# A two-layer decoder: the operations of an attention element in another order

### What does this kernel compute?

```python
def _L0_xattn_ref(query, key, value, Wq, bq, Wk, bk, Wv, bv, Wo, bo):
    q = (query @ Wq.T + bq).reshape(B, Lq, HEADS, HEAD_DIM).transpose(0, 2, 1, 3)
    k = (key @ Wk.T + bk).reshape(B, Lk, HEADS, HEAD_DIM).transpose(0, 2, 1, 3)
    v = (value @ Wv.T + bv).reshape(B, Lk, HEADS, HEAD_DIM).transpose(0, 2, 1, 3)
    energy = jnp.einsum('bhqd,bhkd->bhqk', q, k) / jnp.sqrt(jnp.float32(E))
    attn = jax.nn.softmax(energy, axis=-1)
    out = jnp.einsum('bhqk,bhkd->bhqd', attn, v)
    out = out.transpose(0, 2, 1, 3).reshape(B, Lq, E)
    return out @ Wo.T + bo
...
x = x + _L0_attn_ref(_layernorm(x, axis=-1), ...)
x = x + _L0_xattn_ref(_layernorm(x, axis=-1), ctx_1024, ctx_1024, ...)
x = x + _L0_ffn_ref(_layernorm(x, axis=-1), ...)
...  # layer 1 the same way, with a retention and another feed-forward
```

### Which lines change?

The list of each engine is put in another order, with the waits that go with it. The third of the keys projected at the iteration's beginning is the second (`project_k(1)`), and the first and third stand together at its end; the value thirds come in the order 2, 1, 0; `score(0, 1)` and `score(0, 2)` of the next element stand in this iteration, the first of them right behind `turned_score(7)`; and score groups that stood right behind one another are partly set apart. No operation is added or removed. The core of the diff on TensorE, with the other engines' lines that matter:

```diff
@@ sync: the load of a later element's context
-                            sp.wait_ge(S["v_ready1"], b + 1)
+                            sp.wait_ge(S["v_ready0"], b + 1)
@@ tensor: beginning of an element
                     if live(local, 0):
-                        if live(local, -1):
-                            pe.wait_ge(S["max_done32"], b)
...
+                        pe.wait_ge(S["max_done02"], b + 1)
                         score(0, 0, h, DOUBLES[1])
...
                     if live(local, 0):
-                        pe.wait_ge(S["max_done01"], b + 1)
-                        score(0, 2, h, DOUBLES[0])
+                        if live(local, -1):
+                            pe.wait_ge(S["max_done30"], b)
+                        score(1, 0, h, DOUBLES[0])
                         fill(local)
+                    if live(local, 1, 2):
+                        if live(local, 0):
+                            pe.wait_ge(S["max_done00"], b + 1)
+                        project_k(1, 1 - h, 2)
...
-                    if live(local, 1, 2):
-                        project_k(0, 1 - h, 3)
...
@@ tensor: end of an element, behind turned_score(7)
-                    if live(local, 0):
-                        pe.wait_ge(S["max_done10"], b + 1)
-                        score(2, 2, h, DOUBLES[0])
+                    if live(local, 1):
+                        if live(local, 0):
+                            pe.wait_ge(S["max_done31"], b + 1)
+                        keys_placed(pe, 0, 0, b + 2)
+                        keys_placed(pe, 0, 1, b + 2)
+                        keys_placed(pe, 0, 2, b + 2)
+                        pe.wait_ge(S["q_stack"], b + 2)
+                        score(0, 1, 1 - h, DOUBLES[0])
                     if live(local, 2, 2):
                         if live(local, 0):
-                            pe.wait_ge(S["max_done31"], b + 1)
+                            pe.wait_ge(S["max_done32"], b + 1)
                         pe.wait_ge(S[f"ctx_in{h}"], ctx_loads(layer, it, h, 2))
-                        project_k(1, h, 2)
-                        project_k(2, h, 3)
+                        project_k(0, h, 3)
+                        project_k(2, h, 2)
                     if live(local, 0):
+                        pe.wait_ge(S["max_parts1"], b + 1)
+                        pe.wait_ge(S["rows_done0"], b + 1)
+                        turn_max(1)
+                        if live(local, 1):
+                            pe.wait_ge(S["max_done01"], b + 2)
+                        score(2, 2, h, DOUBLES[0])
...
                         turned_score(0, h)
-                        pe.wait_ge(S["max_parts1"], b + 1)
-                        turn_max(1)
-                        pe.wait_ge(S["max_done22"], b + 1)
-                        score(3, 0, h, DOUBLES[0])
+                    if live(local, 1):
                         if live(local, 2):
                             pe.wait_ge(S["k_done2"], b + 3)
-                        score(3, 2, h, DOUBLES[1])
+                        score(0, 2, 1 - h, DOUBLES[1])
...
                         turned_score(1, h)
-                    if live(local, 1):
-                        if live(local, 0):
-                            pe.wait_ge(S["max_done30"], b + 1)
-                        keys_placed(pe, 0, 0, b + 2)
-                        keys_placed(pe, 0, 1, b + 2)
-                        keys_placed(pe, 0, 2, b + 2)
-                        pe.wait_ge(S["q_stack"], b + 2)
...
-                        score(0, 1, 1 - h, DOUBLES[0])
+                        pe.wait_ge(S["max_done22"], b + 1)
+                        score(3, 0, h, DOUBLES[0])
@@ scalar: end of an element
                     if live(local, 2, 2):
-                        if live(local, 1):
-                            act.wait_ge(S["k_part2"], b + 2)
-                        act.wait_ge(S["k_ready1"], b + 3)
-                        copy_k(1, 2)
+                        act.wait_ge(S["k_ready0"], b + 3)
+                        copy_k(0, 3)
                         act.wait_ge(S["k_ready2"], b + 3)
-                        copy_k(2, 3)
+                        copy_k(2, 2)
@@ gpsimd: the split of a later element's keys
-                        pool.wait_ge(S["k_done0"], b + 3)
+                        pool.wait_ge(S["k_done1"], b + 3)
                         first_part(b + 2)
```

More of the change, by code:

```diff
@@ L605, in element @@
                     if live(local, 0):
-                        if live(local, -1):
-                            pe.wait_ge(S["max_done32"], b)
-                        if peeled(local, 0):
-                            pe.wait_ge(S["k_done2"], b + 2)
+                        pe.wait_ge(S["max_done02"], b + 1)
                         score(0, 0, h, DOUBLES[1])
@@ L617, in element @@
                     if peeled(local, B):
-                        pe.wait_ge(S["max_done30"], b)
+                        for j in range(KC):
+                            pe.wait_ge(S[f"max_done3{j}"], b)
                         project_out(0)
[L620 to L624, removed]
                     if live(local, 0):
-                        pe.wait_ge(S["max_done01"], b + 1)
-                        score(0, 2, h, DOUBLES[0])
+                        if live(local, -1):
+                            pe.wait_ge(S["max_done30"], b)
+                        score(1, 0, h, DOUBLES[0])
                         fill(local)
+                    if live(local, 1, 2):
+                        if live(local, 0):
+                            pe.wait_ge(S["max_done00"], b + 1)
+                        project_k(1, 1 - h, 2)
+                    if live(local, -2):
+                        pe.wait_ge(S["outs_done"], b - 1)
+                        if peeled(local, B - 1):
+                            pe.wait_ge(S["max_done00"], b + 1)
+                        spread_sums(3)
                     if live(local, -1):
-                        if live(local, -2):
-                            pe.wait_ge(S["outs_done"], b - 1)
                         if peeled(local, B):
@@ L640, in element @@
                     if peeled(local, B):
-                        pe.wait_ge(S["max_done32"], b)
                         project_out(1)
-                    if live(local, 0):
-                        pe.wait_ge(S["max_done02"], b + 1)
-                        score(1, 1, h, DOUBLES[0])
+                    if live(local, 0, 1):
+                        if live(local, 1):
+                            pe.wait_ge(S["k_done1"], b + 2)
+                        if peeled(local, 1):
+                            pe.wait_ge(S[f"ctx_in{h}"], ctx_loads(layer, it, h, 0))
+                        project_v(2, h, 2)
+                    if live(local, 0):
+                        keys_placed(pe, 1, 0, b + 1)
+                        keys_placed(pe, 1, 1, b + 1)
+                        keys_placed(pe, 1, 2, b + 1)
+                        pe.wait_ge(S["max_done10"], b + 1)
+                        score(2, 0, h, DOUBLES[0])
                         fill(local)
                     if live(local, 0, 1):
-                        pe.wait_ge(S["v_done0"], b + 1)
-                        project_v(2, h, 2)
-                    if live(local, -2):
-                        if live(local, 1):
[L652 to L657, removed]
+                        if live(local, -2):
+                            pe.wait_ge(S["fin_done"], b - 1)
+                        project_v(1, h, 3)
                     if live(local, -1):
@@ L662, in element @@
                         project_out(2)
+                    if live(local, 0):
+                        pe.wait_ge(S["max_done20"], b + 1)
+                        score(2, 1, h, DOUBLES[0])
+                        fill(local)
                     if live(local, 0, 1):
-                        pe.wait_ge(S["max_done11"], b + 1)
-                        project_v(1, h, 1)
-                    if live(local, 0):
[L667 to L671, removed]
+                        pe.wait_ge(S["v_done1"], b + 1)
+                        project_v(0, h, 3)
                     if live(local, -1):
@@ L678, in element @@
                     if live(local, 0):
[L679 to L685, removed]
+                        pe.wait_ge(S["max_done21"], b + 1)
+                        score(1, 2, h, DOUBLES[0])
                         fill(local)
-                        pe.wait_ge(S["max_done12"], b + 1)
-                        score(2, 1, h, DOUBLES[1])
+                        pe.wait_ge(S["v_done0"], b + 1)
+                        score(1, 1, h, DOUBLES[1])
                         fill(local)
@@ L695, in element @@
                     if live(local, 0):
-                        pe.wait_ge(S["max_done20"], b + 1)
-                        score(1, 0, h, DOUBLES[0])
+                        pe.wait_ge(S["max_done12"], b + 1)
+                        score(3, 1, h, DOUBLES[0])
                         fill(local)
```

(88 more changed lines are left out.)

### What did one profiled run look like?

How to read it: one execution, slowest core, us unless ns; L and a number is a source line. 1 busy time by engine, 2 the same in 40 slices (tenths; PEclk the granted TensorE clock), 3 DMA queues, 4 the chain that set the end, 5 groups by cost and what they waited for, 6 DMA issues and landing times.

```text
span 1816.8 us, 60418 instructions
## 1 busy us (share of the span) xinstructions
PE 1721.6 (95%) x25710; PEld 1220.0 (67%) x25710; DVE 1295.3 (71%) x2281; ACT 1197.0 (66%) x1782; POOL 871.8 (48%) x369
## 2 busy tenths in 40 slices
PE   8979999999999999998999979999999999999998
PEld 6846777777777777766444747777777777777765
DVE  6777777787887878773233477787887777777862
ACT  2237777777777777772333247777777777777763
POOL 3155556666666555520000356666665555566610
PEclk9989999999999999999899989999999999999999
DMA  3065555555555555530000065555555555555510
GB/s 95 1 156 143 140 135 135 135 143 149 143 144 139 146 144 142 135 99 1 0 0 34 2 163 138 139 146 148 143 140 143 145 144 139 135 135 135 146 54 21
DMA packets 80362, 207.91 MB, mean 114 GB/s; under 512 B 17576, under 2 KB 20656, under 8 KB 80048
## 3 DMA queue, kind: packets, MB, share of 16 engines
q1 hardware_dynamic: 80304, 207.07, 44.8%
HBM read 54.51 MB, written 0.92 MB: 31 GB/s over the span
## 4 chain that ended last, share of the span: by engine, by line
PE 45%; POOL 38%; ACT 10%; DVE 3%; issue 3%; POOLq 0%; ACTq 0%; DVEq 0%
POOL kT L1381 10%; POOL kroom L1389 10%; PE sums L548 10%; POOL kroom L1385 9%; POOL kroom L1377 9%; ACT kT L900 6%; PE turned L533 6%; PE ring L527 4%; PE ring L502 4%; PE ring L496 3%; PE sums L779 3%; ACT qstack L919 2%; PE turned L791 2%; DVE bankmax L1162 1%; PE turned L418 1%
## 5 line engine op out<-in xcount | busy, mean ns | idle before, releaser
L1162 DVE TENSOR_REDUCE bankmax<-ring 128x2 f32<-128x1000 f32 x768 | 894.6, 1197 | 242.0 <-PE ring L527 241.9
L913 ACT ACTIVATE pT<-turned 128x1344 f32<-128x1344 f32 x512 | 660.7, 1290 | 186.1 <-PE turned L533 177.4
L1377 POOL TENSOR_TENSOR kroom<-kT,w_zero 128x1500 bf16<-128x1500 f32 x64 | 171.9, 2686 | 520.3 <-ACT kT L900 520.3
L533 PEld LDWEIGHTS turned<-qstack,kstack 128*128 128x128 bf16 x6144 | 331.2, 98 | 116.0 <-issue 73.7
L533 PE MATMUL turned<-qstack,kstack 128*128 128x112 bf16 x6144 | 389.2, 213 | 11.9 <-ACT pT L913 11.5
L548 PE MATMUL sums<-pT,v 128*32 128x112 f32 x12288 | 347.1, 261 | 9.7 <-ACT qstack L919 5.5
L548 PEld LDWEIGHTS sums<-pT,v 128*32 128x32 f32 x12288 | 285.7, 110 | 87.6 <-issue 58.3
L527 PE MATMUL ring<-kstack,qstack 64*64 64x500 bf16 x3072 | 286.7, 395 | 36.7 <-DVE bankmax L1162 20.8
L919 ACT CAST qstack<-sums 2x224 bf16<-2x224 f32 (+1 forms) x512 | 171.3, 335 | 86.7 <-PE sums L540 83.7
L502 PE MATMUL ring<-w_c_wv,ctx_room 128*128 128x128 f32 x1488 | 211.2, 285 | 0.0
L1389 POOL TENSOR_TENSOR kroom<-kT,kroom 128x1500 bf16<-128x1500 f32 x64 | 194.4, 3038 | 9.2 <-POOL kroom L1385 0.5
(11 more groups left out here) (220 smaller groups left out, 1465.2 us busy)
## 6 DMA issues: line engine op xcount, KB each, us to landing
kstack<-kroom SPq DMA_DIRECT2D x768, 187.5 KB, 3.7
ctx_room<-ctxT_dram SPq DMA_DIRECT2D x64, 750.0 KB, 5.5
qall<-cT SPq DMA_DIRECT2D x12, 336.0 KB, 6.3
kroom<-m_w_dram SPq DMA_DIRECT2D x1, 1024.0 KB
ctx_room<-m_w_dram SPq DMA_DIRECT2D x1, 1024.0 KB
x<-xT_dram SPq DMA_DIRECT2D x2, 448.0 KB, 3.9
outT_dram<-x SPq DMA_DIRECT2D x4, 224.0 KB, 1.9
kroom<-f_w_dram SPq DMA_DIRECT2D x2, 256.0 KB, 3.3
```

The source lines that it names most:

```text
L533: r = mm(turned_scores[0:KW, kt // TPC, kt % TPC * UW:(kt % TPC + 1) * UW], kstack[:, h, u, AT[kt]:AT[kt] + KW], qstack[h][:, u, :, :], st ...
L913: nc.scalar.activation(pT[:, u].rearrange("p t q -> p (t q)").rearrange("p (j c) -> p j c", j=KC), turned_scores[0:KW, :, :TPC * UW], ACT. ...
L1162: V.tensor_reduce(bankmax[:, at:at + 2, j], ring[:, banks, :KCW], AX.X, ALU.max).then_inc(S[f"max_done{i}{j}"], 1)
L1377: G.tensor_tensor(kpart[0], kT[:], zero(KEYS), ALU.add).then_inc(S["k_part0"], 1)
```

### What were the times without the change?

| what | before |
|---|---|
| time, median of 3 runs | 1824.88 us (1823.93 to 1835.14) |
| the profiled execution: its own time, its span | 1818.61 us, 1816.8 us |
| busy in the span: PE, VectorE, ScalarE, GpSimd | 95%, 71%, 66%, 48% |
| chain that ended last: PE, POOL (GpSimd), ACT (ScalarE) | 45%, 38%, 10% |
| PE busy from 300 to 500 us (attention of layer 0) | 195.07 of 200 us, granted clock 1.00 |

### What did the forecast say?

The prediction took the loop through GpSimd's split as the bound, lengthened from 21.8 to about 25.8 us per element by a 14.0 us return; 1825 + 238 gave about 2063 us, between 2010 and 2115.

### Faster or slower?

Run time went up by 19.8%.

The kernel after takes 2184.38 us (median of 3 runs, 2177.24 to 2189.65) against 1824.88 us before: a ratio of 1.198, 95% interval 1.193 to 1.204, slower by 360 us, or 6.0 us for each of the 60 elements whose keys are made inside the loop. The forecast was 2063 us with a range up to 2115.

What follows compares the result with a forecast made beforehand.

Steps and rivals of the forecast that it cites:

- the loop through GpSimd: Chain of waits before the change: a loop through GpSimd's split, 21.84 us per element, paces the kernel, not TensorE (195 of 200 us busy).
- The return closes through the placed keys and the next element's first score: After the change: `score(0, 1)`, ahead of two key projections, needs all three key parts placed, the last landing after 3.7 us.
- The return from the split's end to the next split takes 14.0 us: Placement 3.7, TensorE 9.9 and 0.8 us to the split give 14.4, taken as 14.0 for sooner placement, instead of 10.0.
- 60 turns of 4.0 us, 238 us: Thirty elements in each of two layers, the loop going from 21.8 to about 25.8 us, add 238 us to 1825.
- Score groups set apart are worth nothing: On TensorE: separation saves a few tenths of a microsecond per element, worth nothing as TensorE no longer sets the pace.
- The strongest way to the other side: `score(0, 1)` does not wait for key placement; separated score groups save 0.3 us per element, about 1805 us; faster by over 1%: 0.04.

### Why the prediction had the right loop and the wrong size

**The main cause.** The change put the first score of the next element ahead of the key projections in TensorE's list. That score needs the next element's keys, which GpSimd splits and the DMA places, and its queries, which GpSimd spreads behind the split; and the key third that starts the next split ends 9.7 us of TensorE work behind the start of that score, even at full clock. So split, placement, TensorE's work and copy form one loop that must go round once per element: 27.8 us where the kernel before had 21.8. With the two next-element scores replaced by the same amount of work that needs neither input, and every engine in the new order, the kernel took 1800.87 us, 1.2% under the kernel before, in place of 2184.38. All of the slowdown is therefore that wait and what it brings, the lower clock behind it included.

**TensorE at 95% busy is not the bound; the loop through GpSimd is (right, by a small margin).** In the kernel before GpSimd was busy for 48% of the span, yet on 38% of the chain, and the busy shares show nothing of the loop. But TensorE's own work stood close behind it: with neither input waited for, TensorE had no idle time and GpSimd's splits came 21.20 us apart, against 21.75 in the kernel before (mean from the third split of a layer on).

**The return closes through the placed keys and the next element's first score (right, incomplete).** The chain after shows the placement (2.96 us) straight ahead of that score. The prediction named the keys alone; the spread queries are a second gate 1.35 us earlier (515.80 against 517.15 us). With the wait for the keys alone moved away, a pause of 2.77 us stayed and the kernel took 2021.89 us.

**The return from the split's end to the next split takes 14.0 us (wrong; here the step failed).** The prediction priced TensorE's part of the return at 9.9 us, by durations from a trace whose attention stages ran at a granted clock of 1.00, and left a slower clock as a remark without a number. In the turn of the kernel after from 502.35 to 530.18 us TensorE's part took 12.1 us, with 3.1 for the placement and 0.8 for the copy together 16.0. In the 5 us behind the pause the granted clock was 0.50, and what lies in them is on the loop: the two key thirds took 3.63 us there, and 1.87 us in the run that filled the pause with four matmuls of no use. There TensorE's part took 9.7 us at a granted clock of 1.00, so the work itself was priced well; the clock, put at nothing, is worth 2.5 us in such a turn (27.83 against 25.30 us).

**60 turns of 4.0 us, 238 us (too small by 122 us).** That turn is one of the dearest: over both layers the two key thirds took 3.4 us on average (3.0 to 3.6). From the third split of a layer on, the splits stood 21.75 us apart on average in the kernel before, 27.59 in the kernel after, and 25.89 with the pause filled. So the longer loop at full clock costs 4.1 us a turn, close to the 4.0 forecast, and the lower clock 1.7 us on top. On the whole, filling the pause brought the kernel to 2088.54 us, the ratio from 1.198 to 1.149, and 0.049 of 1825 us is 90 us. The other 270 us are the loop at full clock, some 240 us in 58 such turns, and some 30 us at the layers' beginnings and ends, which the forecast did not look at. For instance, from the second split to the third of the first layer it takes 27.5 us in the kernel before, 29.7 in the kernel after and 32.9 with the filled pause. What makes these places longer is not shown.

**Score groups set apart are worth nothing, since TensorE no longer sets the pace (fits, but no run has them alone).** In the kernel before TensorE waited 9.6 us for VectorE between 300 and 800 us; in the kernel after it waited for nothing but the keys there, and the loop set the time all the same. With both inputs out of the way the whole new order ran 1.2% faster, and TensorE's idle time went from 4.9 to 0.0 us in 200; what part of that the score groups have is not shown.

**The strongest way to the other side**, 1805 us if the placed keys were not what the score waits for, did not come about: TensorE waited for them once per element, 4.5 us on average. That the kernel with both inputs out of the way took 1800.87 us is no support for it: that kernel got there because its scores read other inputs.

What stays open: whether this order can be had without the wait, for instance with the split spread over two engines or started an element earlier, was not tried. Putting the next element's first score, `score(0, 1)`, back to the iteration's end alone is not enough: the kernel took 2015.14 us, since the second one, `score(0, 2)`, then waits for the keys and `score(0, 1)` for a pair of banks.

### What carries over to other kernels?

Before an operation is moved in a software pipeline, follow each of its inputs back until the path meets the operation's own list again, and add up one turn. Here an operation that stands a few places earlier in TensorE's list lengthened such a loop by 4.1 us a turn, though GpSimd was busy for less than half of the time. Price what stands right behind a new TensorE pause at the lower clock too, and look at whether that work lies on the loop: here that was another 1.7 us. When one gate is taken away in a test and a pause stays (here 2.77 us of over 4), look for the second gate that stood behind it.

### What did the runs show of the hardware?

A pause of TensorE cost twice, and a shorter one did so too. In the kernel after, a pause of 4.2 us was followed by 5.0 us at a granted clock of 0.50. In the kernel that no longer waited for the next element's keys there but still for its spread queries, the pause was 2.77 us; the stretches behind two successive pauses had 0.75 and 0.57, and the two key thirds took 2.5 and 3.2 us there, where they take 1.87 at full clock (start:end, length, busy us of PE, PEld, VectorE, ScalarE and GpSimd with counts, then granted clock, DMA share, GB/s):

```profile
509.00:512.00 3.00, 3.00 (x10) 1.14 (x10) 1.20 (x1) 0.70 (x2) 0.00 (x0) 0.75 0.93 232
...
534.50:538.30 3.80, 3.80 (x10) 1.56 (x10) 1.20 (x1) 0.68 (x1) 0.00 (x0) 0.57 0.97 226
```

And with 13 more small matmuls per element in the pause, the second layer's loop fetched instructions again and again, though the same loop ran free of that in the first: 163 packets on the instruction queue in place of 44, gaps of 3.4 us on TensorE, and turns of up to 36 us. Four larger matmuls, which took 3.6 us in place of 3.1, did not bring that about (45 packets).
